# Gate and up of two hidden chunks for the first four token tiles made during the front, weights loaded first, xn of those tiles transposed by TensorE

### What does this kernel compute?

```python
xn = layernorm(x)
logp = log_softmax(xn); p = exp(logp)
cross = einsum('bid,bjd->bij', p, logp)
kl = sum(p * logp)[:, :, None] - cross
attn = softmax(-kl); a = einsum('bij,bjd->bid', attn, xn)
gate = einsum('bsd,hd->bsh', xn, wg)      # weights int32 / 127, 3072 hidden
up = einsum('bsd,hd->bsh', xn, wu)
h = silu(gate) * up
return x + a + einsum('bsh,dh->bsd', h, wd)
```

### What was edited?

The weights of hidden chunks 0 and 1 (gate and up) come in two extra transfers by GpSimd's queue, into the space of x tiles 14 and 15, the first at once and the second when the first tile of x is there. TensorE transposes xn of tiles 0 to 3 and ScalarE takes them out of PSUM; the DMA transposes of these four go. Gate and up of the two chunks for these 512 tokens are made during stages 1 to 4 into PSUM banks 2, 3, 6 and 7, stay there until the end of the front, and are copied to `scr` before attention; silu and the product follow beside attention. The gate and up passes of chunks 0 and 1 leave those tokens out. Scores have banks 0 and 1 early and 5, 0, 1 later, in place of 0, 1, 6, 7. Transposes have one bank each. The matmuls on zeros go from 24 + 8 + 8 to 18. The identity matrix is asked for from ScalarE's queue.

```diff
+XEARLY = 4
+
+
+
+AHEAD = 2
+AHEAD_BANK = [(2, 3), (6, 7)]
+TA = XEARLY * 128
+
+
+AHEAD_AT = {1: ([], [(0, 0)]), 2: ([(1, 0)], [(0, 1)]),
+            3: ([(1, 1)], [(2, 0), (2, 1)]), 4: ([(3, 0)], [(3, 1)])}
+WARM = 18
...
-        keys = NT if k > NT else max(k - 1 if k <= 6 else k - 2, 0)
+        keys = NT if k > NT else max(k - 1 if k <= XEARLY + 1 else k - 2, 0)
...
-SCORE_BANK = [(0, 1, 6, 7)[n % 4] if n < NEARLY else n % 2
+
+NTHIRD = sum(len(UNITS_AT[k]) for k in range(XEARLY + 2))
+XN_BANK, P_BANK = 5, 4
+SCORE_BANK = [n % 2 if n < NTHIRD or n >= NEARLY else (XN_BANK, 0, 1)[n % 3]
               for n in range(len(UNITS))]
...
+        def wa_sl(c, gu, c0, n):
+            o = (NT - AHEAD) * 2 * D + (c * 2 + gu) * D + c0
+            return x_bf[:, o:o + n]
+
+        def gate_a(c):
+            return scr[:, c * D:c * D + TA]
+
+        def up_a(c):
+            return scr[:, c * D + TA:c * D + 2 * TA]
...
+                if t == NT - AHEAD:
+
+                    sy.wait_ge(s_ahd, 1)
...
-                if k < NT:
+                if XEARLY <= k < NT:
...
+            def load_ahead(c):
+                o = c * 2 * D
+                g.dma_start(out=wa_sl(c, 0, 0, 2 * D),
+                            in_=wa_hbm[:, o:o + 2 * D]).then_inc(s_wa[c], 16)
+
+            load_ahead(0)
+
+            g.wait_ge(s_xh[0][0], 16)
+            g.wait_ge(s_xh[0][1], 16)
+            load_ahead(1)
...
             def transp_p(t):
                 te.wait_ge(s_pc, t + 1)
-                if t >= 2:
-                    te.wait_ge(s_pTe, t - 1)
+                if t >= 1:
+                    te.wait_ge(s_pTe, t)
                 for dc in range(NDC):
-                    o = tr_p_bank(t) + dc * 128
+                    o = P_BANK * 1024 + dc * 128
                     ins = te.transpose(ps_bf[:, o:o + 128],
                                        p_sl(t, dc * 128, 128), sb_id[:, :])
                 ins.then_inc(s_pTr, 1)
 
+            def transp_xn(t):
+                te.wait_ge(s_xnc, t + 1)
+                if t >= 1:
+                    te.wait_ge(s_xnTe, t)
+                for dc in range(NDC):
+                    o = XN_BANK * 1024 + dc * 128
+                    ins = te.transpose(ps_bf[:, o:o + 128],
+                                       xtok_sl(t, dc * 128, 128), sb_id[:, :])
+                ins.then_inc(s_xnTr, 1)
+
+            def ahead(t, c):
+
+                if c == 0:
+                    te.wait_ge(s_xnTe, t + 1)
+                if t == 0:
+                    te.wait_ge(s_wa[c], 16)
+                for gu in range(2):
+                    out = bank(AHEAD_BANK[c][gu])[:, t * 128:(t + 1) * 128]
+                    for dc in range(NDC):
+                        ins = te.matmul(out, wa_sl(c, gu, dc * 128, 128),
+                                        xnT_sl(dc, t * 128, 128),
+                                        start=(dc == 0), stop=(dc == NDC - 1))
+                if (t, c) == (XEARLY - 1, AHEAD - 1):
+                    ins.then_inc(s_ahd, 1)
...
             def score(n):
                 j, t0, nt = UNITS[n]
-                te.wait_ge(s_xnTd[j], 16)
+                if j < XEARLY:
+                    te.wait_ge(s_xnTe, j + 1)
+                else:
+                    te.wait_ge(s_xnTd[j], 16)
                 for t in new_tiles(n):
                     if t < EARLY:
                         te.wait_ge(s_pTe, t + 1)
@@ -337,6 +405,8 @@
                         te.wait_ge(s_pTd[t], 16)
                 if score_before(n) >= 0:
                     te.wait_ge(s_m1e, score_before(n) + 1)
+                elif SCORE_BANK[n] == XN_BANK:
+                    te.wait_ge(s_xnTe, XEARLY)
...
+                if ii < AHEAD:
+
+                    te.wait_ge(s_gta, ii + 1)
+                    te.wait_ge(s_upa, ii + 1)
...
+                qs = (1,) if b == 0 and hcb < AHEAD and th == 0 else (0, 1)
                 for dc in range(NDC):
-                    for q in range(2):
+                    for q in qs:
...
-            warm(WARM[-1])
+            for _i in range(WARM):
+                te.matmul(bank(7), ex_sl(1, NT - 1, 0, 128),
+                          ex_sl(1, NT - 1, 0, 512), start=True, stop=True)
             te.wait_ge(s_id, 16)
             n = 0
             for k in range(NT + 2):
@@ -456,10 +536,16 @@
                     n += 1
                 if 1 <= k <= EARLY:
                     transp_p(k - 1)
+                front, behind = AHEAD_AT.get(k, ([], []))
+                for t, c in front:
+                    ahead(t, c)
+                if k < XEARLY:
+                    transp_xn(k)
+                for t, c in behind:
+                    ahead(t, c)
                 for _u in range(units - before):
                     score(n)
                     n += 1
-                warm(WARM.get(k, 0))
...
+            def evac_xnT(t):
+                a.wait_ge(s_xnTr, t + 1)
+                a.activation(dc_view(xnT[:, :], t), tr_view(XN_BANK * 1024),
+                             AF.Copy).then_inc(s_xnTe, 1)
...
+                if k == NT + 1:
+
+
+                    a.wait_ge(s_ahd, 1)
+                    for c in range(AHEAD):
+                        a.wait_ge(s_pc, NT - 1 + c)
+                        a.activation(gate_a(c), bank(AHEAD_BANK[c][0]),
+                                     AF.Copy).then_inc(s_gta, 1)
...
+                a.wait_ge(s_gta, c + 1)
+                a.activation(gate_a(c), gate_a(c), AF.Silu,
+                             scale=S127).then_inc(s_sila, 1)
...
+                o = TA if idx < 2 * AHEAD and idx % 2 == 0 else 0
+                a.activation(e32_sl(idx)[:, o:D], unit2((2 * idx) % 4)[:, o:D],
...
+            v.wait_ge(s_ahd, 1)
+            for c in range(AHEAD):
+                v.wait_ge(s_pc, NT - 1 + c)
+                v.tensor_copy(out=up_a(c), in_=bank(AHEAD_BANK[c][1])).then_inc(
+                    s_upa, 1)
+            for ii in range(12):
+                attend_evac(ii)
+            for c in range(AHEAD):
+
+                v.wait_ge(s_att, 12)
+                v.wait_ge(s_sila, c + 1)
+                v.wait_ge(s_upa, c + 1)
+                v.tensor_tensor(out=hact_sl(c, 0, TA), in0=gate_a(c),
+                                in1=up_a(c), op=ALU.mult).then_inc(s_ha, 1)
+            for ii in range(12, NT):
```

More of the change, by code:

```diff
@@ L33 @@
 EARLY = 8
-WARM = {-1: 24, 1: 8, 2: 8}
+XEARLY = 4
[5 more added lines that the diff above has]
+WARM = 18
 QUARTERS = 10
@@ L100, in build_nc @@
     wd_hbm = nc.dram_tensor("wd", [NBLK * 128, HBLK * D], I32,
+                            kind="ExternalInput").ap()
+    wa_hbm = nc.dram_tensor("wa", [128, AHEAD * 2 * D], I32,
                             kind="ExternalInput").ap()
@@ L146, in build_nc @@
         s_pTd = [sem("pT_in%d" % t) for t in range(NT)]
+        s_wa = [sem("ahead_in%d" % c) for c in range(AHEAD)]
         s_gu = [sem("gu_in%d" % b) for b in range(2)]
@@ L159, in build_nc @@
         s_ate = sem("att_ev")
+        s_upa = sem("up_ahead_ev")
+        s_ha = sem("h_ahead")
         s_hact = sem("hact")
@@ L169, in build_nc @@
         s_m1e = sem("score_ev")
+        s_xnTe = sem("xnT_ev")
+        s_gta = sem("gate_ahead_ev")
+        s_sila = sem("silu_ahead")
         s_silu = sem("silu")
         s_pTr = sem("p_tr")
+        s_xnTr = sem("xn_tr")
+        s_ahd = sem("gateup_ahead")
         s_m1 = sem("score")
@@ L202, in wu_sl @@
             return pT_gu[:, o:o + 128]
+        x_bf = x_sb[:, :].bitcast(BF16)
+        def wa_sl(c, gu, c0, n):
[5 more added lines that the diff above has]
+            return scr[:, c * D + TA:c * D + 2 * TA]
         def hact_sl(hcb, t0, n):
@@ L227, in att_bank @@
             return 2 + 3 * (ii % 2)
-        def tr_p_bank(t):
-            return (4 + t % 2) * 1024
         def dc_view(ap, t):
@@ L252, in load_x @@
                     sy.wait_ge(s_x[t - 3], 16)
+                if t == NT - AHEAD:
+                    sy.wait_ge(s_ahd, 1)
                 sy.dma_start(out=xs(t), in_=x_r[:, t, :]).then_inc(s_x[t], 16)
             load_x(2)
-            sy.dma_start(out=sb_id[:, :], in_=id_hbm[:, :]).then_inc(s_id, 16)
             for t in range(3, 5):
@@ L413, in down @@
                     te.wait_ge(s_wd[b % 2], (b // 2 + 1) * 16)
+                    if b == 0:
+                        te.wait_ge(s_ha, AHEAD)
                     te.wait_ge(s_hact, last - 1)
@@ L511, in evac_score @@
                              bias=st_nls[:, j:j + 1]).then_inc(s_m1e, 1)
-            for t in range(2):
-                a.dma_start(out=xs(t)[:, 512:1024],
-                            in_=x_r[:, t, 512:1024]).then_inc(s_xh[t][1], 16)
+            a.dma_start(out=xs(0)[:, 512:1024],
+                        in_=x_r[:, 0, 512:1024]).then_inc(s_xh[0][1], 16)
+            a.dma_start(out=sb_id[:, :], in_=id_hbm[:, :]).then_inc(s_id, 16)
+            a.dma_start(out=xs(1)[:, 512:1024],
```

(29 more changed lines are left out.)

### What does the profiler show before the change?

The page is one execution under the profiler, slowest core; times in us unless marked ns, Lnnn a source line. Parts: engine busy times, 40 slices in busy tenths (PEclk is TensorE's granted clock), DMA queues, the critical chain, the costliest instruction groups (busy, mean ns, idle before and its releaser), DMA issues.

```text
span 749.1 us, 9346 instructions; the slowest of 8 cores (746.1 to 749.1 us)
## 1 busy us (share of the span) xinstructions
PE 738.6 (99%) x3764; PEld 366.3 (49%) x3764; DVE 244.1 (33%) x301; ACT 124.8 (17%) x204; POOL 29.0 (4%) x38
## 2 busy tenths in 40 slices
PE   8999999999999999999999999999999999999997
PEld 3654664664666444444444444444444444444443
DVE  6753020020122111551137211641147111731156
ACT  5776104104100111001110111001110111001100
POOL 2321000000000100000000000000000000000000
PEclk9999999999999999999999999999999999999999
DMA  9997000000600670621024300730043300000037
GB/s 239 245 178 129 1 0 1 1 1 0 97 18 1 95 130 1 107 35 28 1 43 70 58 1 0 113 55 3 0 66 48 56 1 1 0 1 1 1 153 296
DMA packets 33306, 42.58 MB, mean 57 GB/s; under 512 B 26352, under 2 KB 26608, under 8 KB 30960
## 3 DMA queue, kind: packets, MB, share of 16 engines
q0 software_dynamic: 2592, 18.88, 15.9%
q1 hardware_dynamic: 30240, 22.45, 12.5%
q10 hardware_dynamic: 432, 0.66, 0.2%
HBM read 46.17 MB, written 8.39 MB: 73 GB/s over the span
## 4 chain that ended last, share of the span: by engine, by line
PE 94%; DMA 3%; SPq 1%; issue 1%; DVE 1%; POOL 0%; DVEq 0%; POOLq 0%
PE ps L390 22%; PE ps L404 22%; PE ps L440 22%; PE ps L341 12%; PE ps L367 5%; PE ps L363 5%; PE ps L365 5%; DMA xnT<-xntok 2%; SPq L268 1%; DMA x_sb<-x 1%; SPq L262 0%; POOL xntok L287 0%; PE ps L326 0%; PE ps L430 0%; DVE st_bn L561 0%
## 5 line engine op out<-in xcount | busy, mean ns | idle before, releaser
L404 PE MATMUL ps<-xnT,pT_gu 128*128 128x512 bf16 x768 | 173.6, 379 | 0.0
L390 PE MATMUL ps<-xnT,pT_gu 128*128 128x512 bf16 x768 | 173.6, 379 | 0.0
L440 PE MATMUL ps<-ex_hd 128*128 128x512 bf16 x760 | 165.0, 379 | 0.0
L640 DVE TENSOR_TENSOR ex_hd<-scr,ps 128x1024 bf16<-128x1024 f32 x48 | 58.6, 1221 | 279.9 <-ACT scr L542 279.9
L646 DVE SCALAR_TENSOR_TENSOR x_sb<-ps,x_sb 128x1024 f32<-128x1024 f32 x95 | 115.7, 1224 | 41.4 <-PE ps L440 41.4
L404 PEld LDWEIGHTS ps<-xnT,pT_gu 128*128 128x128 bf16 x768 | 75.1, 98 | 90.6
L390 PEld LDWEIGHTS ps<-xnT,pT_gu 128*128 128x128 bf16 x768 | 75.2, 98 | 90.5
L440 PEld LDWEIGHTS ps<-ex_hd 128*128 128x128 bf16 x760 | 74.4, 98 | 89.7
L542 ACT ACTIVATE scr<-ps 128x1024 f32<-128x1024 f32 x48 | 49.2, 1024 | 413.4 <-PE ps L404 413.4
L341 PE MATMUL ps<-pT_gu,xnT 128*128 128x512 bf16 (+1 forms) x584 | 114.0, 357 | 1.9 <-DMA xnT<-xntok 1.9
L341 PEld LDWEIGHTS ps<-pT_gu,xnT 128*128 128x128 bf16 x584 | 57.5, 99 | 55.9 <-issue 2.8
(11 more groups left out here) (32 smaller groups left out, 125.4 us busy)
## 6 DMA issues: line engine op xcount, KB each, us to landing
o<-x_sb SPq DMA_DIRECT2D x15, 512.0 KB, 2.8
x_sb<-x SPq DMA_DIRECT2D x14, 512.0 KB, 5.9
pT_gu<-wg POOLq DMA_DIRECT2D x6, 1024.0 KB, 10.2
pT_gu<-wu POOLq DMA_DIRECT2D x6, 1024.0 KB, 16.4
ex_hd<-wd POOLq DMA_DIRECT2D x6, 1024.0 KB, 10.1
x_sb<-x ACTq DMA_DIRECT2D x2, 256.0 KB, 4.6
x_sb<-x SPq DMA_DIRECT2D x2, 256.0 KB, 4.5
xnT<-xntok SPq DMA_TRANSPOSE x16, 4.7
```

Of the source, the lines that this page charges most:

```text
L390: te.matmul(gate[:, q * 512:(q + 1) * 512], wg_sl(b, dc, hcb), xnT_sl(dc, th * 1024 + q * 512, 512), start=(dc == 0), stop=(dc == NDC - 1))
L404: ins = te.matmul(up[:, q * 512:(q + 1) * 512], wu_sl(b, dc, hcb), xnT_sl(dc, th * 1024 + q * 512, 512), start=(dc == 0), stop=(dc == NDC ...
L440: ins = te.matmul(out[:, q * 512:(q + 1) * 512], hact_sl(hcb, tt * 128, 128), wd_sl(b, hcb, q * 512, 512), start=(hcb == 0), stop=(hcb == ...
L640: v.tensor_tensor(out=hact_sl(hcb, th * 1024, 1024), in0=e32_sl(idx), in1=unit2((2 * idx + 1) % 4), op=ALU.mult).then_inc(s_hact, 1)
```

### How long did it take before?

| | before |
|---|---|
| time, median of 3 (range) | 751.55 us (750.17 to 751.66) |
| profiled execution, its own time | 750.76 us |
| span of its slowest core | 749.1 us |
| TensorE busy | 738.6 us, 99% |
| VectorE / ScalarE / GpSimd busy | 244.1 / 124.8 / 29.0 us |
| HBM read / written | 46.17 / 8.39 MB |

### Did it help?

Change in run time: +0.74%.

The changed kernel is slower: 756.67 us (median of six executions, 755.85 to 758.38), against 751.21 us before (median of four, 750.17 to 751.66); the ratio is 1.0074, 95% interval 1.0057 to 1.0091.

The account below looks back on a forecast made before the run. The prediction took TensorE, busy 99% of the span, as the bound. Its terms were 751.5 - 7.0 (passes) + 1.3 (front work) + 1.0 (late start) = 746.8 us, range 743.8 to 751.0 in 8 cases of 10.

Parts of the forecast that it names:

- What is taken off later (7.0 us): Gate and up passes before the down matmuls: 32 matmuls of 512 columns fewer on TensorE, 7.0 us saved.
- The idle time of the front takes the new work but for 1.3 us: TensorE before attention: 9.4 to 12.2 us of new work, some 10 us absorbed; attention slips 1 to 2 us.
- The weight transfers cost 1.0 us of late start: DMA engines, early front: two new transfers take 6.6 us together and compete with first x tiles; 1.0 us net late start.
- Four transposes fewer pay the transfers back: DMA engines before attention: four DMA transposes go, which roughly pays back the transfers' 6.6 us, but later.
- Fewer score banks cost little, as ScalarE has idle time: Scores before attention: fewer banks cost little, as ScalarE has idle time in every stretch; no size given.
- The clock comes back, 1.7 us: TensorE, 18 to 26 us: clock of 0.92 and 0.65 recovers if the engine is kept at work, 1.7 us.
- The strongest way to slower: Front: weights push first tiles back 4 us, miss the idle time; attention 9 us later, 753.5 us; chance of slower 0.11.

### Why was the prediction wrong?

It forecast 746.8 us, a gain of 4.7; the kernel took 756.67 us, a loss of 5.5. The main cause is a longer front: the start of attention moved by 12.4 us (median of the cores, 77.8 to 90.2 us), where 2.3 were forecast. Taken apart one after the other, the 12.4 us are: 4.8 for the two weight transfers (with them left out attention started at 85.4 us), 2.1 for the early gate and up (left out too, 83.3 us), 3.5 for the fewer score banks (given back, 79.8 us), and 2.0 for what was left (identity ahead of x tile 1, transposes of xn by TensorE with one bank each, order of the scores, fewer matmuls on zeros). In another order the parts would have other sizes. Against them stand the 6.9 us that the gate and up passes save. The transfers are the largest part: added alone to the old kernel, with nothing that reads them, they moved the start of attention by 6.5 us and the time by 6.5 us.

- **What is taken off later (7.0 us): right.** From the first gate to the first down matmul the kernel took 55.3 us before and 48.4 after, 6.9 us less, and at most 0.6 us of it was lost behind.
- **The idle time of the front takes the new work but for 1.3 us: the mechanism held, but not here.** With the weights for nothing, 7.2 us of early gate and up put back attention by only 2.1 us. In the changed kernel the idle time could not be used: TensorE stood idle from 10.1 to 17.8 us and began the new work at 20.1. It did not wait for the weights. In its order the new work stands behind the transpose of p of tile 0, and that p stands on VectorE behind the statistics of x tile 1, whose second half came at 15.7 us. The step forgot to ask what the filling work stands behind, and when that can be there.
- **The weight transfers cost 1.0 us of late start: the term that failed most.** Their size was right (6.9 us of DMA time in the first 20 us, 6.6 forecast). But in those 20 us the first tiles wait for the DMA engines, so most of the 6.9 us is paid: 4.8 as the last part put in, 6.5 when alone. From 10 to 14 us, when the second half of x tile 1 was waited for, the weights' queue had 59.4% of the engines' time on the slowest core (44.4% or more on every core). That half was read at 15.7 us, at 10.6 with the transfers left out, and at 7.9 in the kernel before. With the identity moved back to its old place, the half tile came at 8.9 us and TensorE waited 10.57 us for the identity instead, and the time was much the same (756.96 us). The Trainium skill, page "DMA: Bandwidth & Descriptors", section "Rules for kernel authors", says that spreading transfers over the issuing engines does not help bandwidth, as all use the same 16 engines; the trace agrees, with a DMA share of 1.03 from 10 to 14 us and three queues at work.
- **Four transposes fewer pay the transfers back: wrong for the most part.** The transfers cost 6.5 us where the four DMA transposes still ran and 4.8 where they did not, so at most 1.7 us came back. The four had been asked for at 8.4 to 17.7 us, behind the transfers that the weights hold back from 1.6 us on. And part of what they freed was not used: with transfers and early gate and up left out the DMA share was 0.07 from 22 to 26 us, as the next x tile is asked for only after xn of tile 4. Equal sums of DMA time are not an exchange when they fall due at different times.
- **Fewer score banks cost little, as ScalarE has idle time: wrong.** The change leaves the scores two banks at first and three later, in place of four. With four given back, in the kernel without early weights and early gate and up, attention started 3.5 us earlier and the time fell from 755.80 to 752.77 us; TensorE's waits for ScalarE from 26 us on fell from 2.4 us (4.0 on the slowest core) to 0.3 to 0.6. ScalarE's spare time is no measure: it works in order, and half of the copies that free banks stand behind the exp of the next tile, which waited for VectorE (7.6 us in six waits on the slowest core, from 26 to 80 us). A bank fewer means that TensorE can run one unit less ahead of that; the transpose of p then comes late as well (VectorE waited 3.8 us for it with fewer banks, 1.6 with four).
- **The clock comes back, 1.7 us: wrong.** It fell instead, to 0.50 (1.2 GHz) from 14 to 22 us on the slowest core, after TensorE had nothing to do. The term had also been read from one core of the kernel before; the other seven had the full clock from 18 to 26 us, so there was nothing to win there. That work brings the clock back did hold where the work could run: with the weight transfers left out it was at 0.82 to 1.00 over the cores from 18 to 22 us, and with the early gate and up left out too at 0.50 to 0.77. Putting the matmuls on zeros back in that last kernel brought it to 0.78 to 1.00 as well, but the kernel took 757.23 us in place of 755.80, so the clock alone is not what the front lacks.

The strongest way to slower, as the prediction told it (weights push tiles back by 4 us and come too late to fill the idle time, 753.5 us), is in part what happened: the tiles came late, the weights did not. It fell 3.2 us short, as it had attention 9 us late and no term for the banks. Asking for the weights only once x tile 1 is there, which would seem to mend it, gave 760.55 us, because TensorE then waited for them until 23.2 us with the transposes of p behind. What stays open is how the last 2.0 us divide (with score banks, matmuls on zeros and the identity's place all given back, attention started at 78.1 to 78.8 us on the four cores where the identity was hardly waited for, and at 80.5 to 82.2 us on the others), and whether weights that come behind several tiles, used only then, would pay; that was not tried. Even with no transfers at all the change cost 1.3 us.

### What carries over to other kernels?

Before idle time of one engine is filled with work from later, ask what that work stands behind in the engine's order, when its operands can be there, and what their transfer pushes back: here the DMA engines were what the first 20 us waited for, and 6.9 us of their time cost 4.8 to 6.5 us. Time that is saved on a shared resource may be worth little at another moment, so compare by stretch and not by sum. And a buffer that the moved work holds is a cost of its own: count how far each producer could run ahead with the buffers it had, not how much spare time its consumer has.

### What did the runs show of the hardware that was not expected?

- A 32 KB transfer may take longer to land than one of 512 KB: the identity, asked for at 2.4 us behind x tile 2 and beside the weights, took 14.7 us to land (weights alone added) or 16.0 us (identity moved back in the changed kernel), and 7.5 us in the kernel before. x tile 2 (512 KB), asked for just ahead of it, was there for VectorE at 14.3 and 14.1 us.
- A transfer of 0.5 MB (1 MB read as int32) took a median of 11.6 us from issue to landing beside the x tiles, while the two together took 6.9 us of the 16 engines' time: latency under load is not the price in DMA time.
- Queues with work moved similar numbers of packets, not equal shares of time: on the slowest core of the changed kernel 102, 93 and 85 packets from 10 to 14 us took 59.4, 28.1 and 15.7% of the engines' time, the largest share for the weights' queue, where one packet took 0.37 us against 0.19 us for one of x.
- Matmuls on zeros at 1.2 GHz are not free: 8 of 512 columns took 3.62 us in the run that put them back, against 1.89 us for the next eight, when the clock had risen, and 1.89 us in the kernel before.
